# Graph network of four layers: PE, ScalarE and VectorE work reordered in the first three stages, one-hot arrays made by broadcast comparisons

## The diff under test

In stage A, PE counts the one-hot arrays of the tick before, after turning `h`, instead of those of the same tick ahead of it; the last ones are counted after the loop. VectorE does the layer norm's small steps ahead of the one-hots, and makes the latter with two instructions (`tensor_tensor` with the block's numbers broadcast along the columns, and kept in bf16) instead of fourteen `tensor_scalar`. ScalarE applies the layer norm ahead of the last copy of `h` and takes the roots one tick earlier. In stages B and C, the turning of the weighed rows moves to the head of PE's tick, and the scan on VectorE moves to its head (C) or nearly there (B), with the rest of stage B's VectorE work reordered around it.

```diff
@@ -325,7 +325,7 @@
         def f32(tile):
             return tile.bitcast(F32)
 
-        hi, lo = rank_tmp[:, 0:C], rank_tmp[:, C:2 * C]
+        hi, lo = (rank_tmp[:, i * C:(i + 1) * C].bitcast(BF16)[:, 0:C] for i in range(2))
         (hist, upto), (end_no, first_no) = ([tile[0:NG, i, :] for i in range(2)] for tile in head_tiles[:2])
         places = head_tiles[2][0:NG].rearrange("p i c -> p (i c)").rearrange("p (c f) -> p c f", f=2).bitcast(I32)
         hist_sum = small[0:NG, 8:9]
@@ -946,16 +946,18 @@
                         pe.wait_ge(*sg["half"].of(old))
                     times(pe, 6 + st.s2, (h_c[:, st.s2], w["L0_gnn_W2_loop"][:, :]))\
                         .then_inc(sg["loop2_done"].sem, 1)
-                if counting:
-                    count(at(0))
                 if st := at(1):
                     pe.wait_ge(*sg["h_rows"].of(st))
                     if old := st.back(1):
                         pe.wait_ge(*sg["h_cols"].of(old))
                     turn(pe, 4, h[:, st.s2]).then_inc(sg["h_turned"].sem, 1)
+                if counting and (st := at(1)):
+                    count(st)
 
             def carry():
 
+                last = C // HOT - 1
+                count(Step(last, last % DEPTH, last // DEPTH, NG))
                 pe.wait_ge(s_places, 2)
                 pe.matmul(psum[5][0:NG, 0:1], later[:, :], hist_sum, start=True, stop=True).then_inc(s_before, 1)
 
@@ -969,6 +971,11 @@
             pe.wait_ge(s_phase, 2)
 
             def phase_b(at):
+                if st := at(1):
+                    pe.wait_ge(*sb_["weighted"].of(st))
+                    if old := st.back(1):
+                        pe.wait_ge(*sb_["scanned"].of(old))
+                    turn(pe, 1, xw[:, st.s2]).then_inc(sb_["src_turned"].sem, 1)
                 if st := at(2):
                     pe.wait_ge(*sb_["scanned"].of(st))
                     pe.wait_ge(*sb_["own_cols"].of(st))
@@ -986,11 +993,6 @@
                     if old := st.back(1):
                         pe.wait_ge(*sb_["mlp_hidden"].of(old))
                     times_cols(pe, 2, x2_c[:, st.s2], w["L2_gnn_W1"][:, :]).then_inc(sb_["mlp1_done"].sem, 1)
-                if st := at(1):
-                    pe.wait_ge(*sb_["weighted"].of(st))
-                    if old := st.back(1):
-                        pe.wait_ge(*sb_["scanned"].of(old))
-                    turn(pe, 1, xw[:, st.s2]).then_inc(sb_["src_turned"].sem, 1)
                 if st := at(2):
                     pe.wait_ge(*sb_["x2_made"].of(st))
                     if old := st.back(1):
@@ -1012,6 +1014,11 @@
             pe.wait_ge(s_phase, 3)
 
             def phase_c(at):
+                if st := at(1):
+                    pe.wait_ge(*sc["weighted"].of(st))
+                    if old := st.back(2):
+                        pe.wait_ge(*sc["scanned"].of(old))
+                    turn(pe, 2 + st.s2, xw[:, st.s2]).then_inc(sc["src_turned"].sem, 1)
                 if st := at(2):
                     pe.wait_ge(*sc["scanned"].of(st))
                     pe.wait_ge(*sc["own_cols"].of(st))
@@ -1024,10 +1031,6 @@
                     if old := st.back(2):
                         pe.wait_ge(*sc["e_cols"].of(old))
                     times_cols(pe, 4 + st.s2, ea_c[:, st.s2], w["L1_gnn_We"][:, :]).then_inc(sc["e_done"].sem, 1)
-                    pe.wait_ge(*sc["weighted"].of(st))
-                    if old := st.back(2):
-                        pe.wait_ge(*sc["scanned"].of(old))
-                    turn(pe, 2 + st.s2, xw[:, st.s2]).then_inc(sc["src_turned"].sem, 1)
                 if st := at(0):
                     pe.wait_ge(*sc["edge_in"].of(st))
                     if old := st.back(1):
@@ -1152,8 +1155,6 @@
             act.wait_ge(s_pool_const, 8)
 
             def phase_a(at, _):
-                if st := at(4):
-                    ln_root(act, sg, 1, st)
                 if st := at(1):
                     act.wait_ge(*sg["loop1_done"].of(st))
                     if old := st.back(2):
@@ -1172,17 +1173,18 @@
 
                     act.activation(half[:, st.s2], rows_of(6 + st.s2), ACT.Relu, scale=0.5)\
                         .then_inc(sg["half"].sem, 1)
+                if st := at(4):
+                    if old := st.back(2):
+                        act.wait_ge(*sg["x1_stored"].of(old))
+                    ln_apply_act(act, sg, 1, st, y1[:, st.s2], x1[:, st.s2])
+                if st := at(3):
+                    ln_root(act, sg, 1, st)
                 if st := at(1):
                     act.wait_ge(*sg["h_turned"].of(st))
                     if old := st.back(2):
                         act.wait_ge(*sg["loop2_done"].of(old))
                     act.activation(h_c[0:D, st.s2], psum[4][0:D, :], ACT.Copy)\
                         .then_inc(sg["h_cols"].sem, 1)
-                if st := at(4):
-                    if old := st.back(2):
-                        act.wait_ge(*sg["x1_stored"].of(old))
-                    ln_apply_act(act, sg, 1, st, y1[:, st.s2], x1[:, st.s2])
-
             def store_places():
 
                 act.wait_ge(s_places, PLACES_ALL)
@@ -1549,16 +1551,16 @@
 
                 if old := st.back(2):
                     dve.wait_ge(s_hot_in, old.g + 1)
-                for i in range(HOT):
-                    c = bass.ds(st.g * HOT + i, 1)
-                    dve.tensor_scalar(hot_lo[:, st.s2, i, :], iota_lo[:, :], lo[:, c], None, ALU.is_equal)
-                    last = dve.tensor_scalar(hot_hi[:, st.s2, i, :, :], iota_hi[:, :, :], hi[:, c], None,
-                                             ALU.is_equal)
-                last.then_inc(s_hot, 1)
+                c = bass.ds(st.g * HOT, HOT)
+                dve.tensor_tensor(hot_lo[:, st.s2], iota_lo[:, :].unsqueeze(1).to_broadcast([P, HOT, LO]),
+                                  lo[:, c].unsqueeze(2).to_broadcast([P, HOT, LO]), ALU.is_equal)
+                high = iota_hi[:, :, :].rearrange("p h n -> p (h n)")
+                dve.tensor_tensor(hot_hi[:, st.s2].rearrange("p i h n -> p i (h n)"),
+                                  high.unsqueeze(1).to_broadcast([P, HOT, 2 * NG]),
+                                  hi[:, c].unsqueeze(2).to_broadcast([P, HOT, 2 * NG]),
+                                  ALU.is_equal).then_inc(s_hot, 1)
 
             def phase_a(at, counting):
-                if counting:
-                    one_hots(at(0))
                 if st := at(4):
                     _, mv, sc = ln_tiles[0]
                     d = sg["ln1_dve"]
@@ -1571,6 +1573,8 @@
                     dve.scalar_tensor_tensor(spread[:, bass.ds(st.g, 1), :].rearrange("p g t -> p (g t)"), t1, 1.0, r,
                                              ALU.mult, ALU.mult).then_inc(d.sem, 1)
                     ln_newton(dve, sg, 1, st, 3)
+                if counting:
+                    one_hots(at(0))
                 if st := at(2):
                     mix(sg, st, nodes[:, st.s], half, y1, "ln1_act")
                     dve.wait_ge(*sg["y1"].of(st))
@@ -1650,33 +1654,20 @@
                     dve.tensor_tensor(x2[:, st.s], x1[:, st.s],
                                       spread_r[1][:, bass.ds(st.g, 1), :].rearrange("p g t -> p (g t)").unsqueeze(2)
                                       .to_broadcast([P, T, D]), ALU.mult).then_inc(sb_["x2_made"].sem, 1)
-                if st := norm:
-                    ln_newton(dve, sb_, 2, st, 0)
-                if st := at(4):
-                    dve.wait_ge(*sb_["mlp2_done"].of(st))
-                    if old := st.back(2):
-                        dve.wait_ge(*sb_["ln2_act"].of(old))
-                    dve.tensor_tensor(y2[:, st.s2], rows_of(4), x2[:, st.s], ALU.add).then_inc(sb_["y2"].sem, 1)
-                if st := norm:
-                    ln_newton(dve, sb_, 2, st, 1)
                 if st := at(1):
                     dve.wait_ge(*sb_["src_turned"].of(st))
                     dve.wait_ge(*sb_["flags_in"].of(st))
                     old = st.back(2)
                     scan(sb_, st, "scanned", seg, s2, psum[1][0:D, :], False, old and sb_["conv_done"].of(old))
                 if st := norm:
-                    ln_newton(dve, sb_, 2, st, 2)
-                if st := at(4):
-                    dve.wait_ge(*sb_["y2"].of(st))
-                    ln_stats(dve, sb_, 2, st, y2[:, st.s2])
-                if st := norm:
-                    ln_newton(dve, sb_, 2, st, 3)
-                if st := at(4):
-                    ln_aggr(dve, sb_, 2, st)
+                    ln_newton(dve, sb_, 2, st, 0)
                 if st := at(0):
                     q = sb_["ids_made"]
                     dve.wait_ge(*sb_["meta_in"].of(st))
                     weigh(sb_, st, src_rows[:, st.s, :, X_PART], xw)
+                if st := norm:
+                    ln_newton(dve, sb_, 2, st, 1)
+                if st := at(0):
                     if old := st.back(DEPTH):
```

(59 more changed lines are left out.)

## The computation

```python
def segsum(m): return jax.ops.segment_sum(m, dst, num_segments=N)
def gconv(x, W, W_loop, b):
    return segsum((x @ W)[src] * edge_weight[:, None]) + x @ W_loop + b

# layer 0: two graph convolutions
h = relu(gconv(x, W1, W1_loop, b1)); h = relu(gconv(h, W2, W2_loop, b2))
x = layernorm(x + (x + h) * 0.5)
# layer 1: attention over edges, 8 heads of 12
s = (K(x)[src] * Q(x)[dst] / sqrt(12)) * E(edge_attr)
s = exp(clip(s.sum(-1), -5, 5))
x = layernorm(x + segsum(V(x)[src] * s) / (segsum(s) + 1e-6))
# layer 2: sum of neighbours and a two-layer perceptron
x = layernorm(x + relu((x + segsum(x[src])) @ W1 + b1) @ W2 + b2)
# layer 3: mean over neighbours, once and twice
n1 = mean_agg(x); n2 = mean_agg(n1)
x = layernorm(x + 0.5 * n1 + 0.5 * n2)
```

## The kernel as it stood

| | |
|---|---|
| median of 3 executions | 4931.71 us (4923.04 to 4939.24) |
| the profiled execution | 4944.22 us, span 4942.6 us |
| busy, share of span | PE 56%, DVE 61%, ACT 46%, POOL 65% |
| chain that ended last, by engine | issue 28%, PE 25%, POOL 16%, DVE 16%, DMA 7%, ACT 5% |
| stage A | from about 130 to 985 us |
| stage B | from about 1000 to 1600 us |
| stage C | from about 1605 to 2185 us |

### One profiled run, no edit

The page is one execution under the profiler, slowest core; times in us unless marked ns, Lnnn a source line. Parts: engine busy times, 40 slices in busy tenths (PEclk is TensorE's granted clock), DMA queues, the critical chain, the costliest instruction groups (busy, mean ns, idle before and its releaser), DMA issues.

```text
span 4942.6 us, 95092 instructions
## 1 busy us (share of the span) xinstructions
PE 2777.8 (56%) x15494; PEld 2102.3 (43%) x15494; DVE 3000.1 (61%) x12233; ACT 2270.0 (46%) x6177; POOL 3229.5 (65%) x3161
## 2 busy tenths in 40 slices
PE   0665655778887788878888767774333211111111
PEld 0655555667776666644444345553222211111111
DVE  2545453567776577769999957775555444444443
ACT  0333334756666566656666635444555311111111
POOL 3533334466665777757666477776777677777777
PEclk9777775789999899989999967775555555555555
DMA  3444359678886888865555445555666533333332
GB/s 80 131 111 115 108 121 145 175 193 223 217 219 186 208 235 228 227 174 143 140 142 141 114 118 135 135 132 136 175 175 173 139 83 79 82 81 80 77 72 55
DMA packets 947731, 704.65 MB, mean 143 GB/s; under 512 B 544486, under 2 KB 882348, under 8 KB 947520
## 3 DMA queue, kind: packets, MB, share of 16 engines
q1 hardware_dynamic: 754770, 499.37, 36.5%
q0 software_dynamic: 100352, 146.21, 15.9%
q10 hardware_dynamic: 92526, 58.22, 4.5%
HBM read 457.84 MB, written 273.29 MB: 148 GB/s over the span
## 4 chain that ended last, share of the span: by engine, by line
issue 28%; PE 25%; POOL 16%; DVE 16%; DMA 7%; ACT 5%; DVEq 1%; POOLq 1%; SPq 1%; ACTq 0%
POOL deep_rows L753 11%; PE bank L377 11%; POOL out_dram L759 5%; PE bank L365 5%; PE bank L383 5%; ACT rows L449 4%; DVE cols L1528 3%; PE bank L926 3%; DMA deep_rows<-x_t,srcs 2%; DVE ln_st L391 2%; DMA deep_rows<-in_x_dram 2%; DVE deep_cols L1528 1%; DVE rows L1539 1%; DVE ln_mv L403 1%; DVE hot_lo L1554 1%
## 5 line engine op out<-in xcount | busy, mean ns | idle before, releaser
L365 PE MATMUL bank<-ident,deep_rows 128*96 128x128 f32 x4312 | 758.7, 323 | 1452.0 <-DMA deep_rows<-mean_t,srcs 853.3
L753 POOL DMA_INDIRECT deep_rows<-x_t,srcs x1176 | 1216.2, 1034 | 517.3 <-issue 339.8
L449 ACT ACTIVATE rows<-rows,ln_s 128x96 f32<-128x96 f32 x2352 | 905.5, 456 | 1079.1 <-DVE ln_s L434 1067.5
L365 PEld LDWEIGHTS bank<-ident,deep_rows 128*96 128x96 f32 x4312 | 570.4, 150 | 1541.1 <-DMA deep_rows<-mean_t,srcs 665.9
L1528 DVE TENSOR_TENSOR_SCAN cols<-flag,cols,bank 96x512 f32<-96x512 bf16 x485 | 618.9, 1276 | 876.2 <-PE bank L365 825.8
L753 POOL DMA_INDIRECT deep_rows<-in_x_dram,meta x392 | 395.5, 1009 | 495.1 <-DMA meta<-meta_t 354.7
L377 PE MATMUL bank<-L_gnn_W,cols 96*128 96x96 f32 (+1 forms) x3136 | 568.6, 298 | 259.0 <-DVE cols L1528 133.3
L377 PEld LDWEIGHTS bank<-L_gnn_W,cols 96*128 96x128 f32 (+1 forms) x3136 | 463.8, 206 | 419.1 <-DVE cols L1528 169.6
L377 PE MATMUL bank<-L_gnn_W_loop,cols 97*128 97x96 f32 x3136 | 569.6, 301 | 0.7 <-ACT cols L1179 0.7
L753 POOL DMA_INDIRECT src_rows<-node_t,meta x392 | 399.0, 1018 | 238.5 <-issue 152.0
L753 POOL DMA_INDIRECT deep_rows<-h_t,srcs x392 | 418.4, 1067 | 166.6 <-issue 123.3
(11 more groups left out here) (176 smaller groups left out, 4736.9 us busy)
## 6 DMA issues: line engine op xcount, KB each, us to landing
deep_rows<-x_t SPq DMA_DIRECT2D x490, 192.0 KB
x_t<-rows SPq DMA_DIRECT2D x294, 192.0 KB
h_t<-rows SPq DMA_DIRECT2D x196, 192.0 KB
deep_rows<-x_own SPq DMA_DIRECT2D x196, 192.0 KB
x_t<-rows ACTq DMA_DIRECT2D x196, 192.0 KB
flag<-flags_b SPq DMA_DIRECT2D x294, 96.0 KB
x_own<-deep_rows SPq DMA_DIRECT2D x98, 192.0 KB, 3.6
flag<-flags_f SPq DMA_DIRECT2D x196, 96.0 KB
```

What stands on the lines that cost most here:

```text
L365: last = pe.transpose(order(psum[bank][0:D, :])[:, :, t], rows[:, t, :], ident[:, :])
L449: last = act.activation(result[:, t, :], y[:, t, :], ACT.Identity, bias=sc[:, st.s2, 6, t:t + 1], scale=sc[:, st.s2, 5, t:t + 1])
L753: pool.indirect_dma_start(out=tile, out_offset=None, in_=table, in_offset=bass.IndirectOffsetOnAxis(ap=index, axis=0), bounds_check=table. ...
```

## Timing with the edit

New time over old: 0.9578, so faster.

The kernel after takes 4724.15 us (median of 4, 4715.75 to 4726.41) against 4930.73 us before: a ratio of 0.9578, 95% interval 0.9557 to 0.9598, or 207 us less. The forecast was 4680 us in a range of 4590 to 4790. The profiled executions have spans of 4724.8 us (after) and 4942.6 us (before).

What follows compares the result with a forecast made beforehand. With stage A's ring cut, each engine's own load was to bound its counting ticks, and POOL's gathers stages B and C. Savings of 190 (A), 55 (B) and 10 (C) from 4932 gave 4677, stated as 4680 us, range 4590 to 4790.

Steps and rivals of the forecast that it cites:

- Stage A's counting part: Stage A's 56 counting ticks: 7.2 us each instead of about 10.6, as the series ring is cut; 190 us saved.
- VectorE's own load: Stage A's counting tick: DVE's 5.2 us, 2.7 of them comparisons, becomes 6.1 us with the new comparisons.
- gathers and transfers hold a tick at about 6.7 us: Stage A: POOL's gathers and the DMA hold the ticks without counting at about 6.7 us (290 us for 43).
- PE also came cheaper: Stage A's counting tick: PE's own load is 6.3 us, less if its clock of 0.75 rises.
- The comparisons: Stage A on DVE: 3,164 columns in two instructions, bounded at 4.6 us by the mix's rate, estimated at 3.5.
- The strongest way to the slower side: Stage A: comparisons and gathers obstruct each other in SBUF; comparisons some 8 us, tick 12.5, kernel 5040 us; slower: chance 0.03.
- Stage B: Turn, scan and convolution no longer follow each other within a tick: about 5.4 us instead of 5.97, 55 us saved.
- what holds the new tick: Stage B: four gathers of 1.02 us, each with 0.3 us of issue ahead, hold the tick at about 5.4 us.
- Stage C: Tick of 5.6 us, with POOL, 77% busy plus issue gaps, nearly full; a gain of 10 us.
- the limit that the forecast named: Stage C: POOL, 77% busy with gaps ahead of its gathers, is nearly full at a 5.6 us tick.
- The total: Whole kernel: 4932 - 190 - 55 - 10 = 4677 us, given as 4680, range 4590 to 4790.
- the rest of A: Stage A's ticks behind the counting ones: they stay as they are, no gain counted.

## Looking back

### Why the prediction was right, and where a term was wrong

**The main cause.** Before, a counting tick of 10.3 us was one ring in series: comparisons on VectorE (2.7 us), the counting matmuls behind them (3.2 us), the turning of `h`, its copy and the layer norm on ScalarE, the mix and the statistics on VectorE, and only then the next comparisons. The change took the counting out of it and let the comparisons run beside the layer norm; a tick fell to 6.4 us, and the counting part from 568 to 361 us. That is 207 of the 218 us by which the two profiled executions differ (the medians differ by 207 us in all). It was shown from both sides: with only the counting moved one tick back the kernel took 4780 us instead of 4929, and with all but that 4772 (one execution each). In stage A the first gave 174 us and the second 169, and together they give 219: each alone opens most of the ring.

**Stage A's counting part: mechanism right, term close.** The forecast was ticks of 7.2 us after 10.6, a saving of 190 us; 6.4 after 10.3, a saving of 207 us, were measured. The forecast left some waiting over VectorE's own load, which it put at 6.1 us (its terms, 5.2 less 2.7 plus 3.5, give 6.0), but hardly any was left: VectorE was busy 274 of 300 us. It also took from the ticks without counting that gathers and transfers hold a tick at about 6.7 us. That was no floor: the counting ticks ran at 6.4 us, and at 5.8 with the old comparisons in the new order. PE also came cheaper: its granted clock rose from 0.75 to 0.89 of 2.4 GHz over the part (a mean of stretches at 1.2 and at 2.4 GHz), and the fourteen matmuls went from 3.22 to 1.69 us.

**The comparisons: right.** The forecast put them at 3.5 us for 3,164 columns; 3.6 us were measured, 1.06 ns for a column ((2025 - 1581)/(1792 - 1372) ns):

```profile
L1555 DVE TENSOR_TENSOR hot_lo<-iota_lo,rank_tmp 128x1792 bf16<-128x1792 bf16 x46 | 93.2, 2025 | 0.8
L1558 DVE TENSOR_TENSOR hot_hi<-iota_hi,rank_tmp 128x1372 bf16<-128x1372 bf16 x46 | 72.7, 1581 | 0.0
```

Put into the kernel before by themselves they made it 45 us slower (ratio 1.0087); with the fourteen old ones in the new order the kernel took 4682 us instead of 4724. So this part of the change works against the rest. The Trainium skill, "VectorE: DVE Perf Modes", section "What auto-detection actually checks", says that an operation of two tensors gets its doubled rate only if every tensor is 16-bit with a step of one; the block's number is here repeated with a step of zero. By that rule one column is to be expected in each cycle, an estimate of 1.04 ns from that page's 0.96 GHz, and the measured 1.06 ns agrees.

**The strongest way to the slower side** was that two-tensor comparisons and POOL's gathers hold each other up, with comparisons of some 8 us. Its mechanism shows, at a smaller size and on the other engine: the comparisons stayed at 3.6 us, and the gathers rose to a mean of 1.33 us from 1.02 with the old comparisons, with single ones of up to 2.57 us. POOL was thus nearly full too (297 of 300 us). The trace shows how: in 300 us all 92 gathers that began inside a comparison ended 0.85 to 0.88 us after its end, and the other 92 lasted 0.99 to 1.01 us. (In other runs a few that began in a comparison's first 0.04 us, or in its last 0.1 us, were not held.) In the four other runs with broadcast comparisons stage A's longest gather lasted 2.45 to 2.76 us; in the kernel before and the two others with fourteen small ones, 1.36 to 1.53. The Trainium skill, "SBUF — State Buffer", section "SBUF: two separate sides", says that a VectorE instruction with two SBUF inputs and a GpSimd instruction that reads SBUF share a pair of ports as a lock: the later one waits for the whole of the earlier. For the gathers the trace agrees: each ends a fixed 0.87 us after the comparison, whether 0.32 or 1.69 us of the comparison were left when it began. The other way round it does not show: 91 of the 92 comparisons there began during a gather, and all kept their length (2.02 to 2.03 and 1.58 us), so none waited for the whole of a gather. There the measurement decides. The same page's section "Who interferes with whom" infers that such an instruction leaves the making of descriptors alone. A gather here reads the numbers of its rows from SBUF as well (`meta`), and no run tells the two parts of it apart.

**Stage B: mechanism right, term too large.** The forecast was 5.4 us a tick instead of 5.97, 55 us. The tick came to 5.5 us (38 matmul records a tick, 1931 of them in 280 us); before, its steady value was 5.9 to 6.0. The gain was 40 us. PE no longer waits for VectorE's scan, for which it waited 49 us in 480 before (1110 to 1590 us). The forecast named the gathers as what holds the new tick. From 850 to 1130 us POOL gathers for 205 us and issues for 72, which is 277 of 280; PE is busy 258 at a clock of 1.00:

```profile
850.00:1130.00 280.00, 258.20 (x1931) 216.16 (x1929) 217.26 (x917) 197.32 (x509) 204.78 (x203) 1.00 0.86 235
```

```profile
POOL src_rows L753 <- issue: 72.0, 192, 2.2
```

Both are nearly full, and no run isolated which of them holds the tick.

**Stage C: the step that failed.** The forecast took stage C to be nearly held by POOL's gathers already and counted a gain of 10 us; it lost 41. With C's old order put back in the kernel after, C took 577 us instead of 620, so the order is the cause. The forecast did not follow VectorE's queue. The scan now stands ahead of the mix and of the layer norm's small steps, and it waits for the rows that PE turns (77 us of 300; 68 before, with less of VectorE's work behind it). ScalarE's program begins its tick with the layer norm, which waits for the small steps (94 us of 300; 77 before), and all its copies stand behind that, the one of the own rows among them, for which PE's convolution waits. So the change closed a new ring in C: PE's turn, scan, mix, small steps, layer norm, copies, convolution, and behind that PE's next turn. (The ring is read from the programs' order and these waits; what the runs show is that the scan's place, beside PE's new order, makes the loss.) PE's granted clock was 0.90 over the stretch, against 0.93 in the kernel before, and one convolution that came after a wait of 1.51 us, at 1673.67, took 3.70 us instead of the usual 2.00:

```profile
1673.67 0.71 PE L377 MATMUL bank<-L_gnn_W,cols 96*128 96x96 f32 x2 [1.51 <-DVE cols L1530]
```

```profile
1673.67 3.70 PE bank L377 x16
```

With only the scan put back behind the statistics, and PE's turn left at the head, stage C took 546 us, the waits for the small steps fell from 94 to 48 us, the clock rose to 0.98, and the whole kernel took 4643 us. POOL held neither 579 nor 620 us. It does hold 546: there its gathers, and about 0.3 us in front of each, fill all of 300 us. So the limit that the forecast named exists, but some 33 us below the 579 of the kernel before, and not 10.

**The total** that was forecast lies 44 us under the measured one (4680 against 4724), and stage C's wrong sign alone is 51 us of difference. The other terms give back 14 (counting 17 us and the rest of A 12 us more than forecast, B 15 us less). That leaves 37, and the terms were measured on a profiled execution of the kernel before that took 12 us more than the median from which the forecast started. The time lies inside the range because the counting term carries it, in spite of stage C.

**What stays open.** Stage B's VectorE order was not tried without PE's, so how B's 40 us divide between them is not known. That a gather waits for the end of the comparison is shown; that it is the comparison's second input that holds it, and not something else in the broadcast form, was not isolated. VectorE's new order of stage C was not tried without PE's.

### What to carry to other kernels

Where no engine is busy over two thirds, look for the ring: write down, for one tick, who waits for whom and in which order each in-order queue takes them, and count how many ticks the ring spans; a lag of one tick in it can be worth more than any shorter instruction in it (here 149 us by itself). Two cuts of one ring do not add up, since the first leaves an engine's own load behind it. Moving an instruction that waits to the head of a queue makes all behind it wait as well: the same kind of move was part of a gain of 40 us in stage B and cost about 74 in stage C. A likely difference, which no run isolated, is ScalarE's program: its layer norm stands at the end of the tick in B and at its head in C.

### What the runs showed of the hardware

Fourteen small comparisons with a per-partition number, 0.19 us apart, took 2.7 us for 3,164 bf16 columns, and two large ones with the number repeated as a second tensor took 3.6: here fewer instructions were slower ones. A gather that POOL issued while such a comparison ran ended 0.87 us after the comparison, 92 times out of 92 in one stretch of 300 us, and so took up to 2.57 us instead of 1.00, without any semaphore between the two; a comparison that began during a gather lost nothing. And 300 us of stage C at a granted clock of 0.98 or at about 0.90 differed by nothing in PE's program, only by where VectorE's scan stood.
